# Preparation of a quantised attention as one block, worked in pairs of token tiles

**Profile.** One profiled execution on the slowest core, in us unless ns is written; L12 is line 12 of the kernel. 1 busy time (PEld: TensorE's weight loads), 2 busy tenths in 40 slices (PEclk: granted clock), 3 DMA queues, 4 the chain that ended last, 5 costly groups with the idle time before them and its releaser, 6 DMA issues. The chain is left out here.

```text
span 2548.7 us, 50934 instructions
## 1 busy us (share of the span) xinstructions
PE 2066.7 (81%) x17553; PEld 1141.6 (45%) x17553; DVE 1796.1 (70%) x3525; ACT 1521.6 (60%) x2776; POOL 888.3 (35%) x811
## 2 busy tenths in 40 slices
PE   4867999999978868999846588888888888567856
PEld 1334656565545644888423233333333333334433
DVE  5776755555555577333558699999999999666865
ACT  3454533333346755333232799999999999454555
POOL 4730000000014614000410377777777776314401
PEclk9778999999989979999957555555555555687989
DMA  6351111212231062222220155544555555110101
GB/s 196 85 225 61 67 66 66 66 68 65 69 118 49 3 261 67 60 69 55 65 91 0 34 92 92 92 92 92 92 92 92 92 92 92 25 46 22 29 1 34
DMA packets 384218, 195.63 MB, mean 77 GB/s; under 512 B 312283, under 2 KB 355547, under 8 KB 381915
## 3 DMA queue, kind: packets, MB, share of 16 engines
q1 hardware_dynamic: 380957, 184.73, 29.2%
q0 software_dynamic: 3072, 8.39, 1.0%
HBM read 95.25 MB, written 23.09 MB: 46 GB/s over the span
## 5 line engine op out<-in xcount | busy, mean ns | idle before, releaser
L2325 ACT ACTIVATE qa_e<-qa_S,qa_nb,qa_sq 128x512 uint8<-128x512 f32 (+1 forms) x805 | 709.3, 891 | 15.6 <-DVE qa_nb L2340 9.0
L2336 DVE TENSOR_REDUCE qa_mx<-qa_S 128x1 f32<-128x512 f32 x1024 | 637.0, 682 | 24.8 <-PE qa_S L2291 22.4
L2291 PE MATMUL qa_S<-qa_kT,qa_qb 128*128 128x512 f16 x1024 | 535.6, 611 | 114.2 <-ACT qa_e L2325 102.7
L2267 POOL CAST qa_pT<-qa_eT 128x2048 bf16<-128x2048 uint8 x256 | 483.9, 1894 | 209.5 <-DMA qa_eT<-qa_e 155.3
L2291 PEld LDWEIGHTS qa_S<-qa_kT,qa_qb 128*128 128x128 f16 x1024 | 90.3, 107 | 455.1 <-ACT qa_e L2325 439.5
L1116 POOL MEMSET rms_nothing<- 128x512 f16 x1 | 0.5, 525 | 580.9 <-POOLq L3324 580.9
L973 PE MATMUL moe_G<-hT,moe_W 128*128 (+1 forms) x792 | 193.7, 381 | 7.1 <-DVE moe_zero L941 7.1
L982 PE MATMUL moe_O<-moe_W,moe_ap 128*128 (+1 forms) x1584 | 194.5, 273 | 4.1 <-DVE moe_ap L937 4.1
L913 ACT ACTIVATE moe_ap<-moe_a 128x512 f16<-128x512 f32 x132 | 83.1, 630 | 192.1 <-DVE moe_a L935 192.1
L2300 PEld LDWEIGHTS qa_O<-qa_V,qa_pT 128*128 128x128 bf16 x4096 | 162.3, 107 | 74.8 <-issue 66.7
L973 PE MATMUL moe_U<-hT,moe_W 128*128 (+1 forms) x792 | 193.8, 381 | 0.0
(11 more groups left out here) (435 smaller groups left out, 3418.1 us busy)
## 6 DMA issues: line engine op xcount, KB each, us to landing
moe_wb<-weights_T SPq DMA_DIRECT2D x264, 128.0 KB, 2.8
moe_W<-in_moe_w SPq DMA_DIRECT2D x40, 384.0 KB, 11.5
moe_W<-in_moe_w SPq DMA_DIRECT2D x11, 1152.0 KB, 14.5
moe_xs_rows<-rms_nothing SPq DMA_DIRECT2D x46, 128.0 KB, 1.9
moe_ys_rows<-moe_ys SPq DMA_DIRECT2D x23, 256.0 KB, 2.1
conv_rows<-conv_parts SPq DMA_DIRECT2D x16, 256.0 KB, 3.6
qa_eT<-qa_e SPq DMA_TRANSPOSE x256, 3.1
conv_qst<-conv_rows SPq DMA_DIRECT2D x96, 32.0 KB
```

The lines of the kernel that those rows point to most:

```text
L2267: nc.gpsimd.tensor_copy(pT[:, u % RING, :, :].rearrange("p (b r) q -> p b r q", r=2), pairs).then_inc(s_cast, 1)
L2291: nc.tensor.matmul(S[:, bank(m), :], qb[:, g // 2, j, g % 2, :], kT[:, g, q * QW:(q + 1) * QW], start=True, stop=True).then_inc(s_S, 1)
L2325: nc.scalar.activation(e8[:, u % RING, q * QW:(q + n) * QW], S[:, b:b + n, :].rearrange("p b c -> p (b c)"), ACT.Exp, bias=nb[:, u % 2:u % ...
L2336: nc.vector.reduce_max(mx[:, i, q:q + 1], S[:, bank(m + q), :], axis=AXX).then_inc(s_mx, 1)
```

**Timings so far.**

- time, median of 3 runs: 2540.09 us (2536.3 to 2545.84)
- time of the profiled execution: 2550.38 us
- its span: 2548.7 us
- busy PE / PEld / DVE / ACT / POOL: 2066.7 / 1141.6 / 1796.1 / 1521.6 / 888.3 us
- granted TensorE clock, mean: 0.78

**Reference program.**

```python
def _fq_sym(x, axis):
    s = jnp.maximum(jnp.max(jnp.abs(x), axis=axis, keepdims=True) / 127.0, 1e-08)
    return jnp.clip(jnp.round(x / s), -127.0, 127.0) * s   # straight-through terms left out

q = (x @ Wq + bq).reshape(1, B * N, H, hd)
kv = (cond @ Wkv + bkv).reshape(1, -1, 2, H, hd)
k, v = (kv[:, :, 0], kv[:, :, 1])
q, k, v = (transposed to heads; q * hd ** -0.5)
q, k, v = _fq_sym(q, axis=-1), _fq_sym(k, axis=-1), _fq_sym(v, axis=2)
attn = _fq_unsigned(softmax(q @ k.T), axis=-1)
out = (attn @ v, heads joined) @ Wp + bp
x = x + tanh(g) * out
```

**Change tried.** The two blocks become one. Context comes in four pieces and is split by ScalarE (high half) and GpSimd (low half); weights likewise. Layernorm statistics stay on VectorE, and its transposes come after the key projections, between the values. The biases of keys and queries are added in PSUM, as two products of a row of ones with the float16 halves of the bias. Keys and queries go by pairs of tiles: VectorE takes the maxima and the division straight from PSUM, GpSimd makes the two float16 halves of the keys and the second copy of the query integers, and TensorE turns each pair as it comes. The factor 1/4 of the queries moves into their scales. Part of the next layer's weights (index 1 of `divided`, `rounded`, `integers`) moves between the query pairs. `vT` shares the context's float32 buffer.

```diff
-            with ExitStack() as head:
-                items = [(cT, a["ctxT"]), (wq, a["qa_wq"]), (wk, a["qa_wk"]), (wv, a["qa_wv"])]
-                run(nc, NormTransposed(nc, head, sh, "qa_hT"), LoadSplit(nc, head, items, "qa_load"))
+            vT = cf
+            QP = inner.enter_context(nc.psum_tensor("qa_QP", [P, 2, 2, D], F32))
...
                 def _(pool):
+                    nc.gpsimd.memset(ones[:, :], 1.0).then_inc(s_ones, 1)
+                    weights_low(wk, wkf, s_wkhi, s_wklo)
...
+                    for c in range(Q):
+                        context_low(c)
+                    weights_low(wv, wvf, s_wvhi, s_wvlo)
+                    weights_low(wq, wqf, s_wqhi, s_wqlo)
+                    for p in range(PAIRS):
+                        key_halves(p)
                     next_weights.greatest(pool)
+                    pool.wait_ge(s_norm, NB)
+                    pool.wait_ge(s_bp, 1)
+                    for t in range(NB):
+                        nc.gpsimd.tensor_tensor(sh.X[:, t, :], sh.X[:, t, :], bp[:, :], ALU.add).then_inc(s_x, 1)
+                    for p in range(PAIRS):
+                        pool.wait_ge(s_qi, p + 1)
+                        nc.gpsimd.tensor_copy(slots(p, 1), slots(p, 0)).then_inc(s_qdup, 1)
...
+                    def project(p, which, parts, w, done):
+                        for i in range(2):
+                            t = 2 * p + i
+                            out = QP[:, p % 2, i, :]
+                            for part in range(2):
+                                nc.tensor.matmul(out, ones[0:1, :], rows16[0:1, part, which, :], start=part == 0, stop=False, skip_group_check=True)
+                            n = 0
+                            for xp, wp_ in PRODUCTS:
+                                for k in range(KT):
+                                    last = nc.tensor.matmul(out, parts[:, xp, k, t * P:(t + 1) * P], w[:, wp_, k * D:(k + 1) * D],
+                                                            start=False, stop=n == 5, skip_group_check=True)
+                                    n += 1
+                        last.then_inc(done, 1)
...
+                    for p in range(PAIRS):
+                        keys(p)
+                    pe.wait_ge(s_wvlo, 1)
+                    for p in range(PAIRS):
+                        values(p)
+                        rows_turned(p)
+                    pe.wait_ge(s_wqlo, 1)
+                    pe.wait_ge(s_evk, PAIRS)
+                    queries(0)
+                    queries(1)
+                    for p in range(PAIRS):
+                        keys_turned(p)
+                    for p in range(PAIRS):
+                        values_turned(p)
+                    for p in range(PAIRS):
+                        if p + 2 < PAIRS:
+                            queries(p + 2)
+                        queries_turned(p)
...
+                    def divided(p, scales_, inverse, floor, freed):
+                        psum = by_head(QP[:, p % 2, :, :].rearrange("p i d -> p (i d)"))
+                        flat, inv = of_pair(scales_, p), of_pair(inverse, p)
+                        chained(nc.vector.tensor_reduce(out=flat, in_=psum, axis=AXX, op=ALU.max, apply_absolute_value=True))
+                        chained(nc.vector.tensor_scalar(flat, flat, 1.0 / 127.0, floor, ALU.mult, ALU.max))
                         chained(nc.vector.reciprocal(inv, flat))
+                        nc.vector.tensor_tensor(by_head(Z[:, p % 3, :]), psum, inv.unsqueeze(2).to_broadcast(wide), ALU.mult).then_inc(freed, 1)
+                        dve.wait_ge(freed, p + 1)
...
+                    def queries(p):
+                        dve.wait_ge(s_mmq, p + 1)
+                        if p < 3:
+                            dve.wait_ge(s_klo, PAIRS)
+                        divided(p, sq, rq, 4e-8, s_evq)
+                        z = Z[:, p % 3, :]
+                        chained(nc.vector.tensor_scalar(z, z, MAGIC, MAGIC, ALU.add, ALU.subtract))
+                        dve.wait_ge(s_Tk, p + 1)
+                        nc.vector.tensor_scalar(slots(p, 0), by_head(z), 127.0, -127.0, ALU.min, ALU.max).then_inc(s_qi, 1)
...
+                    for c in range(Q):
+                        statistics(c)
+                        if c:
+                            scales(c - 1)
+                    scales(Q - 1)
+                    for p in range(PAIRS):
+                        keys(p)
                     next_weights.start(dve)
+                    low(0)
+                    next_weights.magnitudes(dve, 0)
...
+                    low(7)
+                    value_integers()
...
+                    for p in range(PAIRS):
+                        queries(p)
+                        if p == 3:
+                            next_weights.divided(dve, 1)
+                        if p == 4:
+                            next_weights.rounded(dve, 1)
+                        if p == 5:
+                            next_weights.integers(dve, 1)
```

More of the change, by code:

```diff
@@ new lines, in quantised_attention @@
+            rows = sb("rows", [1, 2, D], F32, inner)
+            rows16 = sb("rows16", [1, 2, 2, D], F16, inner)
+            ones = sb("ones", [1, P], F16, inner)
+            bp = sb("bp", [P, D], F32, inner)
+            bv = sb("bv", [P, KT], F32, inner)
+            stats = sb("stats", [P, NB, 6], F32, inner)
+            mv = sb("mv", [P, NB, 2], F32, inner)
+            std, rstd, shift = (sb(x, [P, NB], F32, inner) for x in ("std", "rstd", "shift"))
+            sk, rk, rq = (sb(x, [P, NB, NH], F32, inner) for x in ("sk", "rk", "rq"))
@@ new lines, in quarter, with columns, target, turned @@
+            def quarter(c):
+                return slice(c * Q, (c + 1) * Q)
+            def columns(c):
+                return slice(c * Q * P, (c + 1) * Q * P)
+            def target(part, p):
+                return sh.hT[:, part, :, 2 * p * P:(2 * p + 2) * P]
+            def turned(p):
+                return HT[:, p % 2, :, :, :].rearrange("p k i q -> p k (i q)")
+            def head_group(t, g):
+                return stack[:, t, g * GH:(g + 1) * GH, :].rearrange("p h s -> p (h s)")
@@ L2031, in _ @@
                 def _(sp):
[L2032 to L2035, removed]
+                    cols = a["ctxT"].rearrange("p (k n) -> p k n", k=KT)
+                    sp.dma_start(wkf[:, :], a["qa_wk"]).then_inc(s_wk, 16)
+                    sp.dma_start(cf[:, :, columns(0)], cols[:, :, columns(0)]).then_inc(s_c[0], 16)
+                    sp.dma_start(rows[:, 0, :], a["qa_bq"].partition_broadcast(1)).then_inc(s_b, 16)
+                    sp.dma_start(rows[:, 1, :], a["qa_bk"].partition_broadcast(1)).then_inc(s_b, 16)
+                    for c in range(1, Q):
+                        sp.dma_start(cf[:, :, columns(c)], cols[:, :, columns(c)]).then_inc(s_c[c], 16)
+                    sp.dma_start(wvf[:, :], a["qa_wv"]).then_inc(s_wv, 16)
+                    sp.dma_start(wqf[:, :], a["qa_wq"]).then_inc(s_wq, 16)
+                    sp.dma_start(bv[:, :], a["qa_bv"]).then_inc(s_wv, 16)
+                    sp.dma_start(bp[:, :], a["qa_bp"].partition_broadcast(P)).then_inc(s_wp, 16)
+                    sp.dma_start(wpf[:, :], a["qa_wp"]).then_inc(s_wp, 16)
                     next_weights.load(sp)
@@ L2039, in _, with context_low @@
                 def _(pool):
-                    pool.wait_ge(s_b4, 2)
-                    nc.gpsimd.tensor_tensor(sh.X[:, :, :], sh.X[:, :, :], bias[:, 2, :].unsqueeze(1).to_broadcast([P, NB, D]), ALU.add)
-                    next_weights.greatest(pool)
+                    def context_low(c):
+                        pool.wait_ge(s_chi, c + 1)
+                        nc.gpsimd.tensor_tensor(cT[:, 1, :, columns(c)], cf[:, :, columns(c)], cT[:, 0, :, columns(c)], ALU.subtract).then_inc(s_clo, 1)
@@ L2044, in _ @@
                 @block.tensor
                 def _(pe):
[L2046 to L2075, removed]
-                                for k in range(KT):
[L2077 to L2089, removed]
@@ new lines, in keys, with values @@
+                    def keys(p):
+                        pe.wait_ge(s_clo, p // 2 + 1)
+                        if p >= 2:
+                            pe.wait_ge(s_evk, p - 1)
+                        project(p, 1, cT, wk, s_mmk)
+                    def queries(p):
+                        pe.wait_ge(s_lo, p + 1)
+                        if p >= 2:
+                            pe.wait_ge(s_evq, p - 1)
+                        project(p, 0, sh.hT, wq, s_mmq)
+                    def values(n):
+                        m, c = divmod(n, Q)
+                        if n >= 2:
+                            pe.wait_ge(s_evv, n - 1)
+                        i = 0
+                        for wpart, xpart in PRODUCTS:
+                            for k in range(KT):
```

(145 more changed lines are left out.)

150 lines of the change are left out of this document (62 added, 88 removed).

**After the run.** New time over old: 0.9846, so faster.

The kernel after takes 2501.82 us in the median of 4 runs (2497.24 to 2505.62); the kernel before, on the same chip, 2542.97 us (2536.3 to 2550.47). The ratio is 0.9846, with a 95% interval of 0.9822 to 0.9871: 33 to 45 us less. The profiled execution took 2503.51 us, with a span of 2501.8 us.

What follows compares the result with a forecast made beforehand. VectorE was taken to bound the preparation (about 148 us): 13 + 30 + 18 + 13 + 27 (queries with next weights) + 4 = 105 us, plus 9 for TensorE's clock, 114; 34 us saved, 2506 us, 2490 to 2524 in 8 cases of 10.

Steps and rivals of the forecast that it cites:

- loads at the block boundary: Between the two blocks of the preparation: VectorE waits 7.16 us at the boundary with its bias loads; this wait is removed.
- the tail in which queries are copied and turned: End of the preparation, 1412 to 1429 us, behind VectorE's last product: shrinks to one pair's copy, transposes and evacuation, some 4 us.
- waits in which no engine works: In the preparation: claimed for both removed waits, the block boundary (7.16 us) and the tail from 1412 to 1429 us.
- Keys were forecast at 30 us: Key stage of the preparation: 30 us in the sum of estimated terms.
- layernorm halves with the next weights 18: Preparation, layernorm's low halves together with the next layer's weights: 18 us in the sum.
- value integers 13: Preparation, making the value integers: 13 us in the sum.
- 3.7 us per key pair: VectorE in the keys: three operations of about 0.69 us, two scalings of some 0.4, three small ones; 3.7 us with gaps.
- first products ready 13 us after the start: Start of the preparation: first term of the sum, 13 us until the first products are ready.
- the splits as pure relief: Preparation: splits of context and weights leave VectorE for GpSimd, with no cost for this in the sum.
- the 9 us added for TensorE's low clock in queries and values: Queries and values: TensorE at clock 0.50 needs near 5 us per query pair against VectorE's 2.9, so 9 us are added.
- nothing else moves: Attention and the other stages: no change expected, since attention can't start before the last query transpose is copied out.
- The forecast's way to be slower: Preparation: two-pair rings don't overlap, the stage takes about 200 us, the kernel ends at 2590 us; chance of slower 0.03.

**Why the prediction was right.**

**The main cause.** The forecast was 2506 us (2490 to 2524), 34 us less than before and all of it in the preparation, which runs from the first layernorm statistics to the last copy into `qT`. The kernel took 2501.8 us. The preparation, which VectorE bounds, went from 148.8 to 115.1 us, and 27.3 of these 33.7 us are time in which VectorE idled: 46.9 us before, 19.6 us after. Its work fell by 6.4 us only (101.9 to 95.5). A run that kept the new one-block, pair-wise order but gave VectorE all the moved work back (bias adds, context and weight splits, key halves) splits the gain: its preparation took 131.1 us, 120.7 of work and 10.4 idle.

| step | preparation | VectorE works | VectorE idles |
|---|---|---|---|
| before to new order, work left on VectorE | −17.7 us | +18.9 | −36.6 |
| from there to the kernel after | −16.0 us | −25.2 | +9.3 |

So the order removes the waits, and the added work, by estimate most of it from the smaller pieces, takes half of that back; moving work to GpSimd and TensorE pays for it. The order alone does not give the 33.7 us. Moving the work in the old order was not run; by the rows of the kernel before it was 26.4 us of VectorE's time. The timed kernels agree: the run with all work on VectorE took 2520.9 us, 19 us above the kernel after.

**Right: the path.** The forecast said that VectorE bounds the preparation and that two kinds of wait go: loads at the block boundary, and the tail in which queries are copied and turned. It called them waits in which no engine works; in the tail ScalarE worked 12.4 and TensorE 10.3 of 16.2 us, and only VectorE idled. The tail fell from 16.2 us to 3.3 us (forecast 4). Turning the queries only behind the last pair again made the preparation 8.9 us longer and the kernel 8.0 us slower. Issuing the loads early in the old order made it 5.6 us shorter, not the sum of the two load waits of 7.2 and 4.5 us, since GpSimd's reduction and the products then came last. The forecast did not name the 14 waits for query products, 6.7 us together, of which one of 2.9 us was left.

**Right: the pair work.** Keys were forecast at 30 us and took 29.2; layernorm halves with the next weights 18 and 18.8; value integers 13 and 14.1. The forecast of 3.7 us per key pair came from the 128x512 and 128x256 rows; 29.2 / 8 = 3.65 us. What left VectorE would have made 26.4 us (13.2 evacuations, 6.7 key halves, 6.5 splits). By an estimate from the rows of both traces the pairs give back about 14.9 us (keys 28.2 us in pairs against 19.9 over 4096 columns, queries 22.1 against 15.5), and operations slowed beside GpSimd some 4.6 us; that leaves 6.9, against 6.4 measured. The Trainium skill's "VectorE: DVE Perf Modes", section on the TRN2 errata, says that a large tile pays SBUF's latency once and small tiles pay it each; the trace agrees in direction (eight multiplications of 128x512 take 5.5 us, one of 128x4096 took 4.43).

**Two terms were mis-sized, and cancel by luck.** The first was "first products ready 13 us after the start". They were ready after 13.6 us, but VectorE began the keys only after 20.2 us, and the sum had taken the one for the other. VectorE waited 10.0 us for the roots of the variances, which ScalarE takes behind the last context piece. Then it still had 6.6 us of statistics to do, 2.0 us of them in one operation on four columns that ended with GpSimd's context split. Moving the roots first, or between the pieces, left the preparation at 115.2 and 114.9 us: the wait came back at the products, or as three operations on four columns that took 7.0 us instead of 0.5 beside GpSimd. With the splits and key halves back on VectorE, and all statistics ahead of the splits, the wait for the roots fell to 0.4 us and the keys began after 15.7 us. So the forecast had the splits as pure relief, while the start is 4.5 us shorter with them on VectorE; whether the order of the statistics or the missing GpSimd work did it was not separated.

The second was the 9 us added for TensorE's low clock in queries and values; it came out at 2.9 us, one wait for query products. The forecast took the clock of the old tail (0.50, the low level of 1.2 GHz) for the whole stretch. In the new kernel's queries the granted clock was 0.50 from 1349.4 to 1358.4 us, after TensorE had idled 5.7 us for the value integers. There TensorE first turned the value integers and then made the products that VectorE waited for, six in 1.46 us. From 1358.9 to 1372.0 us the clock was 1.00, the high level of 2.4 GHz, and six products took 0.83 us; between 1373 and 1380 us it was 0.74 in the mean. VectorE waited for none of these later products. The forecast preparation was 114 us, measured 115.1: the sum is right because +7 and −6 us meet, with 1 us or so in each of the others.

**Right: nothing else moves.** From the attention's first products to the end it is 1115.1 and 1114.8 us. The medians differ by 41 us, more than the preparation's 33.7; the interval, 33 to 45 us, holds both. The profiled executions also differ by 13 us ahead of the preparation, by a stall in unchanged code. Later medians of the kernel before, over 13, 7 and 7 runs, were 2539.4, 2540.3 and 2540.9 us, and the two kernels with the roots moved, with the same preparation within 0.2 us, took 2505.9 and 2503.6 us. So medians scatter by some 4 us here. That the rest of the 41 us is such scatter is argued, not shown.

**The forecast's way to be slower** (pairs passing through the engines one after the other, some 200 us) did not come: in the eight key pairs VectorE works 27.6 of 29.2 us.

**What to carry to other kernels.**

Where one engine bounds a stage and still idles for a third of it, count its waits first: an order that overlaps the pieces can be worth as much as taking work away, but smaller pieces cost that engine time that must be added to the sum (here an estimated 15 us of the 37 won). Then price each moved piece of work by itself, as an exchange: with splits and key halves back on VectorE, 13.4 us of work cost only 4.2 us, because the key halves made the keys 8.9 us longer and the splits filled a wait and left the start 4.5 us shorter. For the first piece, follow program order on the bound engine and on every helper, since the first consumer waits for whatever stands ahead of it, or of its input, there. Products that are ready are not yet products in use.

**What the runs showed of the hardware.**

Short VectorE operations can last as long as a running GpSimd instruction. A scalar_tensor_tensor of 128x4 takes 0.16 us alone. In the kernel after it took 2.02 us (to 1283.30; GpSimd's split ended at 1283.28). With the roots between the context pieces it took 3.60 us (to 1277.47; GpSimd at 1277.45), across the boundary between two GpSimd instructions of 2.1 us. With the roots first, a tensor_scalar of 128x32 took 1.55 us instead of 0.18. A reciprocal of 128x4 beside GpSimd took 0.18 us, and reductions out of PSUM kept 0.68 us. The reverse was seen too: GpSimd's 128x512 float16 copy took 0.61 us alone and 1.54 to 1.60 us when it began beside VectorE's scaling of 2048 columns (1.22 to 1.28 us). The Trainium skill's "SBUF — State Buffer", section "SBUF: two separate sides", says that VectorE and GpSimd have one pair of ports in common, held by whichever begins first for its whole instruction; it names VectorE operations with two SBUF inputs or in a two-port mode. The traces agree for three of these: the scalar_tensor_tensor has two SBUF inputs and was held, the reciprocal has one and was not, and the reduction reads PSUM. The tensor_scalar has one SBUF input and was held; whether it ran in a two-port mode the traces do not show.

With a long row of GpSimd instructions both lose some time: beside GpSimd's 16 bias adds, VectorE's scaling of 4096 columns took 2.70 us instead of 2.29, and the adds 15.2 us, against 11.3 us where they met other VectorE work (in the run with all work on VectorE).

In the kernel after GpSimd stood still for 5.6 us ahead of its partition reduction and 7.1 us behind it, waiting for nothing that the profile shows.
